# Routing of two batches moved to other places in units 11 to 14, and the expert stage's bias parts and selector made within units 13 and 15

## The edit

VectorE's steps of the routing move: the statistics from the end of unit 11 to before its second clips, the norm from the end of unit 12 and the copy of the transposed rows from unit 13 to before the second clips of unit 12, the logits and the choice from unit 14 to before the second clips of unit 13, and the weights from the end of unit 14 to the end of unit 13. TensorE's three steps move one unit forward, to units 12, 13 and 14, with the waits that guard their bank. The parts of `b2` are made in unit 13 and the selector in unit 15, rather than after the last unit.

```diff
+ROUTE_PE = (12, 13, 14)
+SEL_UNIT = 15
...
 # TensorE: weigh(n), slot(n), start of the expert stage
-                if n == ROUTE_UNIT[3]:
+                if n == ROUTE_PE[1]:
                     pe.wait_ge(logits_taken, 1)
-                if n == UNITS - 1:
+                if n == ROUTE_PE[2]:
                     pe.wait_ge(combT_done, 1)
...
-                if n in ROUTE_UNIT[2:]:
+                if n in ROUTE_PE:
                     pe.wait_ge(pv_taken, n)
-                    route(0, ROUTE_UNIT.index(n) - 2)
-                if n == UNITS - 1:
-                    pe.wait_ge(pv_taken, n)
-                    route(0, 2)
+                    route(0, ROUTE_PE.index(n))
...
-                    if n == ROUTE_UNIT[2]:
+                    if n == ROUTE_PE[0]:
                         pe.wait_ge(hT_done, 1)
+                    if n == ROUTE_PE[1]:
+                        pe.wait_ge(logits_taken, 1)
                     queries(n + 2)
                     keys(n + 2)
...
             pe.wait_ge(b2_done, 1)
+            pe.wait_ge(sel_exp_done, 1)
...
 # ScalarE: slot(n)
-                if n == UNITS - 1:
+                if n == ROUTE_PE[2]:
                     route(0, 2)
...
 # VectorE: new function, and slot(n)
+            def bias_parts():
+
+                dve.wait_ge(in_rest, REST * 16)
+                dve.wait_ge(q_filled, (B - 1) * G)
+                chain.link(v.tensor_copy(b2_hi, b2_sb[:]))
+                v.tensor_tensor(b2_lo, b2_sb[:], b2_hi.bitcast(F32), ALU.subtract).then_inc(b2_done, 1)
...
                 if s == 3 and b:
                     residual(b - 1)
-                if n == ROUTE_UNIT[2]:
+                if n == ROUTE_UNIT[0]:
+                    route(0, "stats")
+                if n == ROUTE_PE[0]:
+                    route(0, "norm")
                     route(0, "turned")
+                if n == ROUTE_PE[1]:
+                    bias_parts()
+                    route(0, "logits")
+                    route(0, "choose")
                 if n == ROUTE_UNIT[3]:
                     route(0, "split")
+                if n == SEL_UNIT:
+                    dve.wait_ge(in_exp, 16)
+                    dve.wait_ge(v_filled, 2 * UNITS)
+                    v.tensor_copy(sel_exp, exp_raw).then_inc(sel_exp_done, 1)
                 if s in (1, 2) and b:
                     scale(b - 1, s)
                 clip(n, 1, 0)
                 if s == 2 and b:
                     scale(b - 1, 3)
-                if n == ROUTE_UNIT[3]:
-                    route(0, "logits")
...
-                if n == ROUTE_UNIT[0]:
-                    route(0, "stats")
-                if n == ROUTE_UNIT[1]:
-                    route(0, "norm")
-                if n == ROUTE_UNIT[3]:
-                    route(0, "choose")
+                if n == ROUTE_PE[1]:
                     route(0, "weigh")
...
-            dve.wait_ge(in_exp, 16)
-            dve.wait_ge(v_filled, 2 * UNITS)
-            chain.put(v.tensor_copy(sel_exp, exp_raw))
-            dve.wait_ge(in_rest, REST * 16)
-            chain.link(v.tensor_copy(b2_hi, b2_sb[:]))
-            v.tensor_tensor(b2_lo, b2_sb[:], b2_hi.bitcast(F32), ALU.subtract).then_inc(b2_done, 1)
...
 # GpSimd: each unit
                 add_tiles(n, 0)
+                if n == ROUTE_PE[1]:
+                    gap(0)
                 add_tiles(n, 1)
                 add_rounds(n)
...
-                if n == ROUTE_UNIT[3]:
-                    gap(0)
```

More of the change, by code:

```diff
@@ L319, in build @@
         b2_done = sem("b2_done")
+        sel_exp_done = sem("sel_exp_done")
         w12_hi_done = sem("w12_hi_done")
```

## What the kernel has to compute

```
x = x + attention(layernorm(x), ctx)            # layernorms, q, k, v, rope, scale, clip to +-11, softmax, Wo + bo
h = layernorm(x)
logits = h @ router_w.T                         # tokens x 8
topk_logits, topk_idx = top_k(logits, 2)
combine[t, topk_idx] = softmax(topk_logits)
hmid = gelu(h @ w1[e].T + b1[e])                # for each expert e
y    = hmid @ w2[e].T + b2[e]
x = x + sum over e of combine[:, e] * y[e]
```

## The kernel as it stood

| | |
|---|---|
| time, median of 3 | 305.72 us |
| the profiled execution: time, span | 305.3 us, 303.5 us |
| TensorE (PE) busy | 278.3 us, 92% |
| VectorE (DVE) busy | 256.8 us, 85% |
| GpSimd (POOL) busy | 173.8 us, 57% |
| ScalarE (ACT) busy | 157.2 us, 52% |
| DVE row L945, clips (64) | 52.9 us, mean 856 ns |
| POOL row L1205, half sums (32) | 81.6 us, mean 2551 ns |
| chain that ended last | PE 56%, DVE 18%, POOL 11%, issue 8% |

### Its profile

One profiled execution on the slowest core, in us unless ns is written; L12 is line 12 of the kernel. 1 busy time (PEld: TensorE's weight loads), 2 busy tenths in 40 slices (PEclk: granted clock), 3 DMA queues, 4 the chain that ended last, 5 costly groups with the idle time before them and its releaser, 6 DMA issues.

```text
span 303.5 us, 6278 instructions
## 1 busy us (share of the span) xinstructions
PE 278.3 (92%) x2522; PEld 213.3 (70%) x2522; DVE 256.8 (85%) x379; ACT 157.2 (52%) x225; POOL 173.8 (57%) x94
## 2 busy tenths in 40 slices
PE   5789894699999899999999999998899899979995
PEld 5667573567777687867778786776677489757883
DVE  5887999996979999899899998699988895884543
ACT  2646472336356654444665344545534464648882
POOL 2305765454472677376276739627673674769782
PEclk9999999589999999999999999999999999999999
DMA  6970000000000000032000000000000000000101
GB/s 204 349 243 3 0 2 0 0 3 0 2 2 0 2 0 3 0 140 71 3 0 3 2 0 2 2 0 2 1 2 0 2 0 0 3 1 0 37 0 35
DMA packets 7612, 8.51 MB, mean 28 GB/s; under 512 B 912, under 2 KB 6432, under 8 KB 7328
## 3 DMA queue, kind: packets, MB, share of 16 engines
q1 hardware_dynamic: 7584, 8.12, 8.5%
HBM read 7.59 MB, written 0.52 MB: 27 GB/s over the span
## 4 chain that ended last, share of the span: by engine, by line
PE 56%; DVE 18%; POOL 11%; issue 8%; ACT 3%; DMA 1%; POOLq 1%; DVEq 0%; ACTq 0%
PE ps L438 15%; PE ps L457 15%; POOL w_split L1245 9%; PE ps L383 6%; PE ps L384 5%; PE ps L385 5%; PE ps L492 4%; DVE e_buf L945 2%; PE ps L471 2%; DVE xT_all L893 2%; DVE stats L882 1%; POOL rstd L1197 1%; ACT e_buf L731 1%; DVE cT_all L893 1%; PE ps L389 1%
## 5 line engine op out<-in xcount | busy, mean ns | idle before, releaser
L1205 POOL TENSOR_TENSOR half_sum<-e_buf 128x1024 f32<-128x1024 f32 x32 | 81.6, 2551 | 82.4 <-DVE e_buf L945 82.4
L731 ACT ACTIVATE e_buf<-ps 128x1024 f32<-128x1024 f32 x64 | 64.0, 1028 | 73.0 <-PE ps L438 73.0
L438 PE MATMUL ps<-q_sb,k_rot 32*128 32x256 f32 x1024 | 64.3, 387 | 2.6 <-ACT e_buf L731 2.6
L945 DVE TENSOR_SCALAR e_buf<-e_buf 128x1024 f32<-128x1024 f32 x64 | 52.9, 856 | 10.5 <-ACT e_buf L731 10.3
L457 PE MATMUL ps<-e_buf,v_sb 128*64 128x256 f32 x512 | 59.0, 382 | 2.1 <-DVE e_buf L945 2.1
L438 PEld LDWEIGHTS ps<-q_sb,k_rot 32*128 32x128 f32 x1024 | 49.5, 184 | 14.6 <-issue 10.2
L457 PEld LDWEIGHTS ps<-e_buf,v_sb 128*64 128x64 f32 x512 | 35.7, 137 | 23.6 <-issue 6.2
L1245 POOL TENSOR_TENSOR w_split<-e_buf,w_split 128x512 fp32r<-128x512 f32 x31 | 40.1, 1305 | 13.1 <-ACT w_split L844 9.8
L1210 POOL TENSOR_TENSOR key_sum<-half_sum 128x1024 f32<-128x1024 f32 x16 | 38.9, 2432 | 1.3
L1144 DVE TENSOR_TENSOR e_buf<-e_buf,ps 128x512 f32<-128x512 f32 x32 | 21.4, 685 | 14.7 <-ACT e_buf L838 12.3
L844 ACT CAST w_split<-e_buf 128x512 fp32r<-128x512 f32 x32 | 19.7, 614 | 12.5 <-DVE e_buf L1144 12.5
(11 more groups left out here) (119 smaller groups left out, 512.4 us busy)
## 6 DMA issues: line engine op xcount, KB each, us to landing
w_ffn_raw<-w_t SPq DMA_DIRECT2D x2, 1024.0 KB, 5.1
cT_all<-ctx_in SPq DMA_DIRECT2D x1, 768.0 KB, 8.3
e_buf<-wk SPq DMA_DIRECT2D x1, 512.0 KB, 4.1
e_buf<-wq SPq DMA_DIRECT2D x1, 512.0 KB, 5.1
e_buf<-wv SPq DMA_DIRECT2D x1, 512.0 KB, 6.3
o_sb<-consts SPq DMA_DIRECT2D x1, 512.0 KB
wo_sb<-wo SPq DMA_DIRECT2D x1, 512.0 KB
cT_all<-consts SPq DMA_DIRECT2D x1, 512.0 KB, 3.5
```

The lines of the kernel that those rows point to most:

```text
L438: ins = mm(bank(h)[:, (kt % 2) * NQ:(kt % 2 + 1) * NQ], k_rot[rows, n % 2, half, kt * P:(kt + 1) * P], q_sb[rows, n % 2, half, :], start=( ...
L731: nc.scalar.activation(e_at(n, r)[:, 2 * i:2 * i + 2, :, :].rearrange("p h k q -> p (h k q)"), flat(ps[i][:, :, :]), ACT.Exp, scale=SCALE) ...
L945: v.tensor_scalar(e, e, E_MIN, E_MAX, ALU.max, ALU.min).then_inc(clip_done, 1)
L1205: nc.gpsimd.tensor_tensor(half_sum[:, r, :, :], e[:, :, 0, :], e[:, :, 1, :], ALU.add).then_inc(half_done, 1)
```

## A guess before measuring

In units 12 to 15 TensorE was taken as close to the bound, with VectorE next to it. The terms -1.2 - 1.1 + 1.5 + 2.1 summed to +1.3 us, so 307.0 us, range 303.2 to 310.8 us.

## On the chip

The kernel now needs 2.1% more time.

The changed kernel took 312.53 us (median of 6, 310.78 to 312.58), the kernel before on the same chip 305.40 us (305.20 to 306.23): a ratio of 1.0211, 95% interval 1.0194 to 1.0228. The profiled execution took 312.55 us with a span of 310.8 us, against 303.5 us before.

A forecast was written before the change was run, and what follows sets the result against it.

The forecast's parts named there:

- +1.5 us for unit 12: Unit 12: TensorE waits for power, normalising and transpose in turn, now ahead of the values; estimated loss 1.5 us.
- +1.0 us for units 13 and 14: Two terms: 1.1 us gained from the turned rows' wait in unit 13, 2.1 us lost by unit 15's later clips, rotation, values.
- The holds beside GpSimd: VectorE's operations are held while GpSimd runs: two clips took 2.50 us, a 128x4 subtraction 2.15 us.
- TensorE is close to the bound in these units: Units 12 to 15: TensorE busy 12.00 of 12.00 us, mostly unit 12; VectorE 13.82 of 14.00 us, mostly unit 13.
- The gain of 1.1 us in unit 13: TensorE's 1.1 us wait for the turned rows in unit 13 goes, since that copy moves to unit 12.
- the forecast 2.1 us for the late clips and rotation: Later second clips, rotation and values of unit 15 put 2.1 us on the path.
- The gain of 1.2 us from the bias parts: Start of the expert stage: TensorE's 1.2 us wait for the bias parts goes, since they are made in unit 13.
- moving choice and weights off unit 15's start: Choosing and weighing leave unit 15's start, where TensorE didn't wait for them; that part alone returns nothing.
- The other outcome that was named: Norm before GpSimd, transpose in VectorE's idle 2.34 us, choice beside idle GpSimd: 303.4 us; faster by over 0.3% had chance 0.32.

## Looking back

### Why the prediction missed

The main cause of the 7.1 us: the change put small VectorE operations of the routing ahead of what TensorE needs next, in units 12 and 13, at moments when GpSimd's sums start, and those sums hold them up. With every VectorE and TensorE instruction left in its new place and only GpSimd's sums made to wait for the norm, the choice and the weights, the kernel took 307.8 us instead of 312.5. The holds were 2.1 us in the norm (3.20 us instead of 1.11), 2.1 us in the bias parts and some 4.1 us in the weights, not all of it on TensorE's path. In the profiled execution with those sums waiting, units 12 to 15 took 57.58 us, as before the change (57.60 us) and not 63.55 us; that execution was the fastest, at 306.5 us, and what keeps the median 2.4 us above the kernel before isn't known. The place of the held work matters too: with the sum of unit 12 behind the norm and the bias parts in unit 15, moving the weights back from the end of unit 13 to the end of unit 14, off the path to the rotation for the last unit, brought the kernel from 308.2 to 304.4 us, though sums held the weights there as long (2.14 and 2.45 us).

That a sum holds a VectorE operation is plain in the trace: a 128x4 multiplication takes 2.12 us beside a sum and 0.16 us without one, while a rotation that reads PSUM takes 1.22 us, beside a sum or not. Not every operation on SBUF is held: a 128x4 reciprocal took 0.18 us beside the same sum. By the Trainium skill's page "SBUF — State Buffer", section "SBUF: two separate sides", VectorE and GpSimd share a pair of ports as an exclusive lock, and a VectorE operation with two SBUF inputs or in a two-port mode waits for the whole of a GpSimd operation that started first, if that reads SBUF as these sums do. The trace agrees: the bias subtraction, which takes 0.29 us alone, began 0.10 us after a 2.34 us sum and took 2.40 us.

The steps of the prediction that failed are two terms of its sum, both too small: +1.5 us for unit 12, which measured +4.70 us, and +1.0 us for units 13 and 14 (a gain of 1.1 and a loss of 2.1), which measured +3.20 us. The holds beside GpSimd were named but sized too low, and the slower matmuls behind a wait were put at nothing.

Point by point:

- That TensorE is close to the bound in these units, and VectorE next to it, was right, and so were the direction (slower by over 0.3% had a chance of 0.55) and unit 12 as a place of the loss. The predicted 307.0 us had +1.3 us for a change of +7.1.
- The cost in unit 12 was put at 1.5 us; it measured 4.70 us. The mechanism was the one named (norm and transpose now ahead of the values, a sum starting beside them), the size was wrong: TensorE waited 2.74 us, the transposes add 0.4 us, and the matmuls behind the wait ran at half clock for 1.5 us more. With the sum made to wait for the norm alone, the unit took 13.54 us and the kernel 309.3 us.
- The gain of 1.1 us in unit 13, from the wait for the turned rows, was taken as a plain gain. The wait went, and one of 2.49 us for the logits took its place: they stood behind the bias parts. Together with the forecast 2.1 us for the late clips and rotation the sum had +1.0 us for units 13 and 14; it measured +3.20 us. The bias parts weren't the whole of it: with them in unit 15 alone, the kernel still took 312.3 us, as TensorE met VectorE's held choice and weights in unit 14 instead.
- The clock wasn't in the sum at all. Each of the two waits was followed by a granted clock near half (0.60 and 0.54 in the stretches behind them). With products of no use in the two waits, units 12 and 13 were 1.50 and 0.95 us shorter at a clock of 1.00; but VectorE came forward less than TensorE, which waited longer in unit 14 and ran at a lower clock in unit 15 (0.91), and the kernel took 311.6 us (310.7 to 312.3, against 310.8 to 312.6): no clear gain. A further 1.45 us came in the expert stage, where the clock fell behind waits as long as those before the change; five of the six experiments took 63.3 to 63.4 us there, as before, one 64.8 us, so it isn't a fixed cost of the change; what sets it off isn't shown.
- The gain of 1.2 us from the bias parts at the start of the expert stage was right: TensorE no longer waits there, and unit 15 is 1.95 us shorter, of which 0.6 us are the transposes that moved to unit 14. That moving choice and weights off unit 15's start gives nothing by itself fits: the 1.24 us wait, the transposes and a wait of 0.16 us make up what unit 15 lost. No run tests it alone.
- The other outcome that was named, 303.4 us if the norm runs before GpSimd takes over and the choice meets only its idle stretches, didn't come: the norm began 0.01 us before the sum and was held all the same. Nor does the time show both gains where GpSimd's sums were made to wait for norm and choice: the norm then took 1.12 us and the choice's subtraction 0.17 us, the sums held clips and a rotation instead, and the kernel took 307.8 us. The nearest to it is 304.4 us, with the sum of unit 12 behind the norm, the bias parts in unit 15 and the weights in unit 14; there the choice's subtraction was held (1.96 us).

### What to carry to other kernels

A VectorE operation on SBUF can cost all that is left of the GpSimd operation that runs beside it: before moving a small one onto the path, look up which long GpSimd operation the same semaphore releases, and let the long one wait where it has time to spare. Cutting one wait may only show the next one, as moving the bias parts did (312.3 us): the engine that is late has to become earlier too, so look for the last operation that it has to finish, not for the first one waited for. And price a wait of TensorE in a dense stretch with the slower matmuls that may follow, not by its length alone.

### What was not expected of the hardware

- Waits of TensorE of 2.74 and 2.49 us, in stretches where it was otherwise busy, were each followed by matmuls at the 1.2 GHz level (a 256-column product every 0.21 us instead of 0.12, a 512-column one every 0.43 instead of 0.23). It isn't certain to happen: with GpSimd's order changed, a wait of 2.43 us in unit 14 was followed by a clock of 1.00, and in the expert stage waits of 1.3 and 0.6 us were followed by half clock in the profile after the change and by 1.00 before it.
- Four back-to-back VectorE operations weren't safe from a GpSimd operation that became ready with them: the four normalising operations began 0.01 us before the sum and took 3.20 us together, close to their own 1.1 us and most of the sum's 2.34.
